# Another order of work on four engines: the second half of the experts between the two phases of the scores

### Which function is being tuned?

```python
def reference(x, Wq1, Wk1, Wq2, Wk2, Wv, Wout, Wg, We):   # x: 8 x 512 x 128, f32
    xn = layernorm(x)                                     # over the last axis, eps 1e-5
    # attention without softmax: H = 16 heads of D = 8
    q1, k1, q2, k2 = (rotary(xn @ W.T) for W in (Wq1, Wk1, Wq2, Wk2))
    v = xn @ Wv.T
    s1 = einsum('bqhd,bkhd->bhqk', q1, k1)
    s2 = einsum('bqhd,bkhd->bhqk', q2, k2)
    pattern = where(causal, s1 / D * (s2 / D), 0.0)
    s = einsum('bhqk,bkhd->bqhd', pattern, v).reshape(B, T, C) @ Wout.T
    # mixture of 8 experts, the top 2 chosen by softmax of xn @ Wg
    gate = softmax(xn @ Wg)
    top_val, top_idx = top_k(gate, 2)
    top_w = top_val / (sum(top_val) + 1e-9)
    f = sum over the two of (xn @ We[e]) * top_w
    return x + s * silu(f)
```

### Which lines change?

Only the order of the calls in `step` changes on TensorE, ScalarE, GpSimd and VectorE, with the item offsets that go with it, and the loop begins three steps ahead of the first item where it began four ahead. The functions themselves are the same. A step of TensorE now begins with the increments and the block part; the first half of the experts stands behind the transposes, and the second half between the two phases of the scores.

```diff
--- before.py
+++ after.py
@@ -19,7 +19,7 @@
 EB = BANK // C
 NW = 1 + E // EB
 NCH = T // P
-AHEAD = 4
+AHEAD = 3
 BEHIND = 3
 EPS = 1e-5
 TOPK_EPS = 1e-9
@@ -473,20 +473,20 @@
                 pe.matmul(p_out[:, 0:C], yT[c % 2][:, :], w_outT[:, :], start=True, stop=True).then_inc(out_mm, 1)
 
             def step(at, c):
+                run(increments, at, c, 0)
+                run(from_block, at, c, -1)
+                run(transposes, at, c, 1)
                 run(experts_0, at, c, 1)
+                run(project_out, at, c, -2)
+                run(project, at, c, 2)
+                run(sum_y, at, c, -1)
                 if exists(after(at, 1)) or exists(after(at, 0)):
                     scores_and_states(after(at, 1), (c + 1) % NCH, 0)
                 run(transpose_x, at, c, 3)
+                run(experts_1, at, c, 1)
                 run(values, at, c, 2)
                 if exists(after(at, 1)) or exists(after(at, 0)):
                     scores_and_states(after(at, 1), (c + 1) % NCH, 1)
-                run(increments, at, c, 1)
-                run(from_block, at, c, 0)
-                run(experts_1, at, c, 1)
-                run(transposes, at, c, 2)
-                run(project_out, at, c, -1)
-                run(project, at, c, 3)
-                run(sum_y, at, c, 0)
 
             steps(pe, step)
 
@@ -600,19 +600,19 @@
                                      scale=inv_denom[c % 4][:, 0:1]).then_inc(tanh_ready, 1)
 
             def step(at, c):
+                run(gates, at, c, 0)
                 run(front, at, c, 0)
+                run(weigh_0, at, c, 0)
                 run(copy_y, at, c, -2)
-                run(half_tanh, at, c, -2)
-                run(gates, at, c, 0)
                 run(add_eps, at, c, 3)
+                run(half_tanh, at, c, -1)
+                run(copy_xT, at, c, 2)
                 run(values, at, c, 1)
-                run(copy_xT, at, c, 2)
-                run(weigh_0, at, c, 0)
+                run(weigh_1, at, c, 0)
                 run(mask_state, at, c, 0)
                 run_split(copy_hi, at, c, 2)
                 if is_peeled(after(at, 2), 1, 1 + NW):
                     copy_w_hi(at(2) - 1)
-                run(weigh_1, at, c, 0)
 
             steps(act, step)
 
@@ -714,17 +714,17 @@
             pool.wait_ge(cst_in, 16)
 
             def step(at, c):
+                run(rotate_1, at, c, 1)
+                run(root, at, c, 3)
+                run(negate_mean, at, c, 3)
+                run_split(split, at, c, 2)
+                if is_peeled(after(at, 2), 1, 1 + NW):
+                    split_weights(at(2) - 1)
+                run(finish, at, c, -3)
+                run(add_states, at, c, 0)
+                run(rotate_0, at, c, 1)
+                run(normalise, at, c, 3)
                 run(outer, at, c, 1)
-                run(root, at, c, 4)
-                run(rotate_1, at, c, 2)
-                run(negate_mean, at, c, 4)
-                run_split(split, at, c, 3)
-                if is_peeled(after(at, 3), 1, 1 + NW):
-                    split_weights(at(3) - 1)
-                run(normalise, at, c, 4)
-                run(finish, at, c, -3)
-                run(rotate_0, at, c, 2)
-                run(add_states, at, c, 1)
 
             steps(pool, step)
 
@@ -901,30 +901,30 @@
             dve.wait_ge(cst_in, 16)
 
             def step(at, c):
-                run(least_negated, at, c, -1)
                 run(moments, at, c, 3)
-                run(inverse, at, c, -3)
-                run(mask_scores_0, at, c, -2)
-                run(variance, at, c, 3)
-                if is_peeled(after(at, 0), 0, 1):
-                    halve_experts()
-                run(trig_1, at, c, 0)
-                run(trig_0, at, c, 0)
-                run(sum_experts, at, c, -2)
-                run(keep_chosen, at, c, -1)
-                run(denominator, at, c, -2)
-                run(largest, at, c, 0)
-                run_split(mask_xn, at, c, 1)
-                if is_peeled(after(at, 1), 1, 1 + NW):
-                    mask_weights(at(1) - 1)
-                run(index, at, c, 0)
-                run(mask_scores_1, at, c, -1)
                 run(choose_first, at, c, 0)
                 run(silu, at, c, -3)
                 run(choose_both, at, c, 0)
+                run(times_q1_0, at, c, -2)
                 run(times_q1_1, at, c, -2)
-                run(times_q1_0, at, c, -2)
+                run(variance, at, c, 3)
                 run(gate_out, at, c, -3)
+                run(keep_chosen, at, c, 0)
+                run(denominator, at, c, -1)
+                run(mask_scores_0, at, c, -1)
+                run(sum_experts, at, c, -1)
+                run(inverse, at, c, -1)
+                if is_peeled(after(at, 1), 0, 1):
+                    halve_experts()
+                run(trig_1, at, c, 1)
+                run(trig_0, at, c, 1)
+                run_split(mask_xn, at, c, 2)
+                if is_peeled(after(at, 2), 1, 1 + NW):
+                    mask_weights(at(2) - 1)
+                run(largest, at, c, 1)
+                run(least_negated, at, c, 1)
+                run(mask_scores_1, at, c, 0)
+                run(index, at, c, 1)
 
             steps(dve, step)
```

### What does the profiler show before the change?

The page is one execution under the profiler, slowest core; times in us unless marked ns, Lnnn a source line. Parts: engine busy times, 40 slices in busy tenths (PEclk is TensorE's granted clock), DMA queues, the critical chain, the costliest instruction groups (busy, mean ns, idle before and its releaser), DMA issues.

```text
span 260.9 us, 11728 instructions
## 1 busy us (share of the span) xinstructions
PE 244.7 (94%) x4288; PEld 167.1 (64%) x4288; DVE 231.9 (89%) x736; ACT 214.2 (82%) x900; POOL 219.0 (84%) x373
## 2 busy tenths in 40 slices
PE   8379999999999999999999999999999999998882
PEld 3134665666777776666677777667767777765551
DVE  2396999999999999989999999999999999997662
ACT  1366888989989998998989998989989998997831
POOL 1699798789999899889989999889988999887321
PEclk9995999999999999999999999999999999999997
DMA  5900000000000000000000000000000000000000
GB/s 137 337 15 0 5 4 3 3 14 14 13 13 13 14 15 13 3 14 14 13 13 13 14 15 13 13 4 14 15 10 13 15 14 13 13 14 13 14 23 20
DMA packets 11095, 6.03 MB, mean 23 GB/s; under 512 B 928, under 2 KB 11040, under 8 KB 11040
## 3 DMA queue, kind: packets, MB, share of 16 engines
q1 hardware_dynamic: 10608, 5.09, 6.9%
q10 hardware_dynamic: 432, 0.20, 0.3%
HBM read 3.19 MB, written 2.10 MB: 20 GB/s over the span
## 4 chain that ended last, share of the span: by engine, by line
PE 87%; issue 6%; DVE 2%; ACT 2%; POOL 1%; DMA 1%; POOLq 0%; ACTq 0%
PE bank L382 13%; PE bank L446 13%; PE bank L463 10%; PE bank L287 10%; PE bank L289 7%; PE bank L288 7%; PE bank L371 7%; PE bank L282 5%; PE bank L276 3%; PE bank L309 3%; PE bank L473 2%; PE bank L322 2%; PE bank L257 2%; PE bank L356 1%; PE bank L355 1%
## 5 line engine op out<-in xcount | busy, mean ns | idle before, releaser
L543 ACT ACTIVATE wF<-bank,exp_chosen 128x128 f32<-128x128 f32 x256 | 81.8, 498 | 20.8 <-PE bank L289 16.9
L645 POOL TENSOR_TENSOR kv<-rot,vl 128x1024 f32<-128x1024 f32 x32 | 62.5, 1953 | 0.1
L861 DVE TENSOR_TENSOR qZ<-bank,rot 128x512 f32<-128x512 f32 x64 | 41.2, 686 | 5.9 <-PE bank L446 5.2
L746 DVE TENSOR_TENSOR trig<-bank,cst 128x512 f32<-128x512 f32 (+2 forms) x96 | 42.4, 496 | 3.8 <-PE bank L282 3.8
L382 PE MATMUL bank<-q2Th,k2T 32*64 32x256 f32 x512 | 43.5, 399 | 0.6 <-PE bank L396 0.3
L841 DVE TENSOR_TENSOR s2m<-bank,cst 128x512 f32<-128x512 f32 x64 | 43.0, 672 | 0.0
L446 PEld LDWEIGHTS bank<-kv,s2m 64*64 64x64 f32 x2048 | 33.2, 134 | 15.2 <-issue 15.2
L287 PE MATMUL bank<-w_hi,xnT_hi 128*128 128x512 f32 (+1 forms) x84 | 39.9, 475 | 0.0
L446 PE MATMUL bank<-kv,s2m 64*64 64x64 f32 x2048 | 38.2, 221 | 1.5 <-issue 1.4
L817 DVE TENSOR_REDUCE f<-wF 128x128 f32<-128x1024 f32 x32 | 38.7, 1208 | 0.1
L580 ACT ACTIVATE q2Th<-bank,cst 128x128 f32<-128x128 f32 x128 | 36.9, 386 | 0.0
(11 more groups left out here) (79 smaller groups left out, 551.8 us busy)
## 6 DMA issues: line engine op xcount, KB each, us to landing
x_sb<-in_L_attn_x SPq DMA_DIRECT2D x8, 256.0 KB, 4.5
out<-res SPq DMA_DIRECT2D x32, 64.0 KB, 1.5
w_e<-in_L_ffn_We SPq DMA_DIRECT2D x1, 512.0 KB, 4.5
cst<-shape_consts SPq DMA_DIRECT2D x1, 166.5 KB, 2.7
w_raw<-in_L_attn_Wk ACTq DMA_DIRECT2D x1, 64.0 KB, 2.8
w_raw<-in_L_attn_Wv ACTq DMA_DIRECT2D x1, 64.0 KB, 3.1
w_raw<-in_L_attn_Wq SPq DMA_DIRECT2D x2, 32.0 KB, 2.9
w_raw<-in_L_attn_Wout ACTq DMA_DIRECT2D x1, 64.0 KB, 3.1
```

The costliest lines, as they stand in the source:

```text
L543: mul = nc.scalar.activation(wF[c % 2][:, :, e], p_f[:, (e - half * EB) * C:(e - half * EB + 1) * C], ACT.Copy, scale=exp_chosen[c % 2][:, ...
L645: nc.gpsimd.tensor_tensor(kv[c % 4][:, :].rearrange("p (h d i) -> p h d i", h=H, d=D), k1.unsqueeze(2).to_broadcast([P, H, D, D]), v.unsqu ...
L746: return nc.vector.tensor_tensor(trig[:, :, cols].rearrange("p s (n i) -> p s n i", i=D), qk.unsqueeze(1).to_broadcast([P, 2, n, D]), tab. ...
L861: nc.vector.tensor_tensor(qZ[c % 2][:, half * BANK:(half + 1) * BANK].rearrange("p (s d i) -> p s d i", d=D, i=D), p_z[half][:, :].rearran ...
```

### What were the times without the change?

| | |
|---|---|
| time, median of 3 runs | 261.06 us (260.87 to 263.38) |
| the profiled execution's own time, and its span | 262.68 us, 260.9 us |
| TensorE: matmuls, weight loads | 244.7 us (94%), 167.1 us (64%) |
| VectorE, ScalarE, GpSimd | 231.9 us (89%), 214.2 us (82%), 219.0 us (84%) |
| chain that ended last | TensorE 87%, issue 6%, VectorE 2%, ScalarE 2%, GpSimd 1%, DMA 1% |
| granted TensorE clock, mean | 0.981; about half speed in the fourth of 40 slices (19.6 to 26.1 us) |

### What was predicted before the run?

TensorE was taken to bound the middle, with VectorE also nearly always busy. From 261.1 us, minus 3 for the head, minus 0.5 for the tail, plus 0.7 for the steps gave 258.3 us, range 253.5 to 263.5.

### Faster or slower?

Change in run time: +1.4%.

| | before | changed |
|---|---|---|
| time, median | 261.38 us (4 runs, 260.87 to 263.38) | 266.45 us (4 runs, 264.45 to 266.94) |
| ratio | | 1.0145, 95% interval 1.0104 to 1.0186 |
| profiled execution: own time, span | 262.68, 260.9 us | 266.23, 264.4 us |
| chain that ended last | TensorE 87%, issue 6%, VectorE 2% | TensorE 77%, issue 8%, VectorE 9% |

A forecast was written before the change was run, and what follows sets the result against it.

The forecast's parts named there:

- the sum: Whole kernel: 261.1 - 3 - 0.5 + 0.7 = 258.3 us, from changes in the head, tail and steps.
- -3 us for the head: Head: second half of the experts some 3 us sooner, perhaps at full clock; minus 1 to minus 4, likeliest minus 3.
- -0.5 for the tail: Tail, at the end of the kernel: a gain of perhaps 0.5 us.
- +0.7 for the steps: 28 steps: together 0 to 1.5 us more, entered as 0.7 us.
- TensorE bounds the middle: Middle: matmuls follow each other with hardly a gap, so a steady step stays about 7.18 to 7.23 us.
- VectorE's slot decides: Steady steps: rotary products behind the expert sum must precede the increments, 0.25 us to spare; the mask also comes nearer the scores.
- the strongest way to slower: Rotary products or mask miss their slot by 0.2 us in 28 steps (5.6 us), head keeps half clock: near 266 us.

### Why was the prediction wrong?

The prediction was 258.3 us, faster, with a range up to 263.5; measured were 266.45 us, 1.45% slower than before.

The main cause is a term that the sum lacked: VectorE's small instructions are held while GpSimd works, that is, they take longer and end just behind GpSimd's instruction beside them. In every fourth step (from one item's first scores on TensorE to the next item's) VectorE's gate product takes 0.62 us in the changed kernel instead of 0.28, and the choice of both experts 0.71 instead of 0.21; they end 0.15 and 0.02 us behind GpSimd's final sum and sum of states. That puts the gated product, and with it TensorE's sum of y, 0.8 us later: these steps take 7.92 us where the others take 7.11. In the 26 middle steps there are six of them, 6 x 0.81 = 4.9 us. In an early step of the profiled execution the keeping of the chosen experts took 1.74 us besides, beside GpSimd's outer product; in a second profiled execution it did not.

The proof is the changed kernel with the gate product, the choice of both and the denominator in forms that read one tensor (and leave a factor or a term out of the result), of the same length at the same places: no step of 7.92 us is left, and it takes 0.9927 of the kernel before (0.9889 to 0.9965), while the change has 1.0145; in the kernel before the same three forms give 0.9992. The 26 middle steps took 187.9 us before, 190.2 with the change and 185.7 with these forms, so without the holds the new order is the faster one. A late GpSimd alone is not the cause: with these forms GpSimd began its low part (the input less its high bits) 3.48 to 3.50 us after the step's first scores in two steps of four, against 3.53 in the long steps of the change, and all of these steps in the middle but one took 7.10 to 7.13 us.

The Trainium skill, on the page "SBUF — State Buffer", section "Who interferes with whom", says that a VectorE instruction with two SBUF inputs contends with a GpSimd instruction that reads SBUF, and that the ports which the two share are an exclusive lock. The trace agrees: a denominator of one column took 1.97 us beside an outer product of 1.95, and one-input reductions in place of the gate product and the choice were not held beside the final sum and the sum of states.

What brings the two together here is the new order of both engines at once. The choice and the gate product stand behind the mask of scores as before, but beside them GpSimd now has the final sum and the sums of states; the latter wait for ScalarE, and behind a step with two sums GpSimd comes 0.45 us later, just into VectorE's way. That the two sums make it late is read from the timelines; no run shows it by itself. In the kernel before the normalisation ran there (VectorE, then GpSimd):

```profile
145.58 0.28 DVE L822 SCALAR_TENSOR_TENSOR g<-tanh_f,f 128x128 f32<-128x128 f32 x1
145.79 0.22 DVE L790 SCALAR_TENSOR_TENSOR chosen<-cst,idx,chosen_first 128x8 f32<-128x8 f32 x1
```

```profile
145.62 0.57 POOL L695 TENSOR_SCALAR xn<-x_sb,neg_mean,rstd 128x128 f32<-128x128 f32 x1
146.15 0.45 POOL L704 TENSOR_TENSOR res<-gated,x_sb 128x128 f32<-128x128 f32 x1
```

The gate product took 0.28 us and the choice of both 0.22 in nearly every step; it was the normalisation that grew, to 0.57 us, where the changed kernel's takes 0.45. The final sum began when both were done. Single parts do not explain it: with only the sum over the experts ahead of the rotary products the kernel before took 0.9998 of its time, with that sum put back behind them the changed kernel took 1.0178, and with the old order of GpSimd's calls alone put back 1.0817, since the outer product then met the denominator.

Of the three terms of the sum, -3 us for the head, -0.5 for the tail and +0.7 for the steps, the two profiled executions show 0.0, -1.4 and +4.9 (2.6 in the three early steps, 2.3 in the 26 of the middle). Step by step:

- TensorE bounds the middle, at 7.18 to 7.23 us a step: half right. The undisturbed steps take 7.10 to 7.13, a little better than forecast. But the 0 to 1.5 us for all steps held nothing for VectorE instructions that grow longer beside GpSimd's; VectorE was judged by its order and its durations of before. This is the step that failed: every fourth step took 0.8 us more. The shorter undisturbed steps give part of that back, the early steps add to it, and for all steps together +4.9 us was measured where the sum had +0.7. Of the 2.6 us in the early steps a part is such holds too, the 1.74 us above among them; what the rest is stays open.
- VectorE's slot decides, by the rotary products behind the sum or by the mask: wrong place. VectorE does decide, but in the middle TensorE waited ahead of the sum of y for the gated product, six times, and not ahead of the increments. That the strongest way to slower was put at 266 us, close to the 266.45 measured, is luck: its mechanism was another (0.2 us in each of 28 steps; measured was 0.8 us in one of four).
- A head shorter by 3 us, with the second half of the experts sooner and perhaps at full clock: wrong. That second half began at 19.87 us against 19.77 for the first item, and the second item's scores at 25.78 against 25.80. The clock fell to half again, earlier and for longer (10.2 us at a granted clock of 0.5, against 6.8): now the first half of the experts ran at half clock, 1.92 us for its two matmuls. Other profiled executions in the new order on TensorE reached these scores at 25.8 to 28.6 us. The kernel before with only its sum moved, or with one-input forms, reached them at 26.9, so a part of this is not the change; how much of it is stays open.
- A tail shorter by 0.5 us: shorter indeed. The part behind the 26 middle steps is 1.4 us shorter, but 1.0 us of that was one gap in the block part of the kernel before (`issue`, which the profile ties to no engine).

### What carries over to other kernels?

When an order of work is changed on VectorE and GpSimd, lay the two orders side by side and look which short VectorE instructions with two inputs come to stand beside long GpSimd instructions: an instruction of one column took 1.97 us there. In a profile such a hold is not listed as a wait; it shows as a longer duration, so compare the shortest and the longest duration of a line, not its mean, and look whether its end agrees with an end on GpSimd. Look at both engines, as GpSimd's instruction can be the one that grows. A one-input reduction at the same place took the hold away here; one input alone is no promise, as a `tensor_scalar` of eight columns took 0.45 us in most steps of the kernel before and 0.22 at its shortest.

### What did the runs show of the hardware that I had not expected?

- With a fill of zeros, which reads nothing, in the place of GpSimd's final sum, VectorE's `tensor_scalar` of eight columns took 0.83 us in a long step: it lasted through the subtraction that stands ahead of the fill and through the fill, until 158.28 with the fill's end at 158.26. In the changed kernel the same `tensor_scalar` took 0.46 us and ended between that subtraction and the final sum. What makes the difference was not tried.
- The half clock in the head lasted 6.8 us in the profiled execution before and 10.2 to 13.7 us in the other profiled executions, those of the kernel before with small edits among them (10.2): the head of one execution is a poor base for a forecast.
